# Exponentials per head out of PSUM with their sums, token copies by DMA, rotary halves in banks of their own

## What was changed

Exponentials: ScalarE reads the scores straight from banks 6 and 7, one instruction per head, with the negated maximum as bias and the sum as a second output; the subtraction and the sum on VectorE are gone, and the banks are free after the sixteenth exponential. Tokens: four transposes per unit and one copy make a token-major tile, and ten DMA transfers place it in window order for both halves of the partitions. Rotary: the columns of the weights are reordered so that a bank holds one half of every head; VectorE has two products per bank, not three. The product `ms` has one buffer. The hardware loops are written out, all counts are constants, and the joint weights are built inside the turn.

```diff
--- before.py
+++ after.py
-XD_SLOTS = TILES * WT + 2
-XD_USE = 3
-XD_USES = XD_SLOTS // XD_USE
-XD_FIRST_USED = ((0, 1), (2, 3), (4,), (5,))
-XPAD = 3 * W
-
-
+MOVES = 10
...
+        def run_turns(turn):
+
+            for v in range(-1, UNITS + 1):
+                turn(Turn(v))
...
+            def move_tokens(k, off):
+
+                if k.unit(off) is None:
+                    return
+                ring_emptied(sp, k, "y", off * TILES - 1, 2, 3)
+                ring_emptied(sp, k, "xt", off, 0)
+                for r in range(0, P, 2 * W):
+                    sp.dma_start(x_win[r:r + W, 1:TILES, 0, :], x_tok[P - W:P, 0:TILES - 1, :]).then_inc(S["x_moved"], 16)
+                    sp.dma_start(x_win[r + W:r + 2 * W, :, 0, :], x_tok[0:W, :, :]).then_inc(S["x_moved"], 16)
+                    for i in range(1, WT):
+                        sp.dma_start(x_win[r:r + 2 * W, :, i, :], x_tok[W * (i - 1):W * (i + 1), :, :]).then_inc(S["x_moved"], 16)
...
         @block.tensor
...
-                c = XPAD + t * P
+                c = t * P
                 for n in range(n0, n1):
-                    i = t * 4 + n
-                    wait(pe, S["prod_ready"], g * 4 + (n - PROJ_GAP[i] + 1))
-                    mm(ps[:, PROJ_BANK[i], :], xsa[:, c:c + P], wqk[:, n * 512:(n + 1) * 512], start=True, stop=True).then_inc(S["qk_full"], 1)
-
-            def window_tokens(k, off, i0, i1):
-
+                    wait(pe, S["prod_ready"], g * 4 + n - 2)
+                    mm(ps[:, (g * 4 + n) % 3, :], xsa[:, c:c + P], wqk[:, n * 512:(n + 1) * 512], start=True, stop=True).then_inc(S["qk_full"], 1)
+
+            def token_major(k, off):
 
                 if k.unit(off) is None:
                     return
-                if i0 == 0:
-                    pe.wait_ge(S["xsa_ready"], k.v + off + 1)
-                for i in range(i0, i1):
-                    bank, full = ring_take(k, ("xd", off, i))
-                    for j in range(XD_USE):
-                        c = (XD_USE * i + j) * W
-                        last = tr(bank[:, j * P:(j + 1) * P], xsa[:, c:c + P], ident)
-                    last.then_inc(full, 1)
+                pe.wait_ge(S["xsa_ready"], k.v + off + 1)
+                bank, full = ring_take(k, ("xt", off, 0))
+                for t in range(TILES):
+                    last = tr(bank[:, t * P:(t + 1) * P], xsa[:, t * P:(t + 1) * P], ident)
+                last.then_inc(full, 1)
 
             def to_features(k, off, i0, i1):
...
-                if k0 == 0:
-                    needed = [("p", off, 0), ("p", off, 1)] + [x for x in RING if x[:2] == ("xd", off // TILES) and x[2] in XD_FIRST_USED[t]]
+                if k0 == 0 and t == 0:
+                    pe.wait_ge(S["x_moved"], (k.v + off // TILES + 1) * (MOVES * 16))
                 for n in range(k0, k1):
-                    bank, full = ring_take(k, ("y", off, n), *(needed if n == 0 else []))
+                    bank, full = ring_take(k, ("y", off, n), *([("p", off, 0), ("p", off, 1)] if n == 0 else []))
                     wp, e = n // 2, n % 2
+                    rows = slice(64 * e, 64 * e + 64)
                     for i in range(2):
-                        wi = 2 * wp + i
-                        last = mm(bank[:, i * 256:(i + 1) * 256], xd[64 * e:64 * e + 64, t * WT + wi + 2 * (1 - e), :],
-                                  pT[64 * e:64 * e + 64, :, W * wi:W * wi + W], start=True, stop=True)
+                        w = 2 * wp + i
+                        last = mm(bank[:, i * 256:(i + 1) * 256], x_win[rows, t, w, :], pT[rows, :, W * w:W * w + W], start=True, stop=True)
                     last.then_inc(full, 1)
...
+            def build_joint(k, j):
+
+                if k.unit(0) is None or k.unit(0)[1]:
+                    return
+                if j == 0:
+                    pe.wait_ge(S["mw_loaded"], k.unit(0)[0] * 32 + 32)
+                taken = [ring_take(k, ("m", 0, 2 * j + e)) for e in range(2)]
+                for i in range(4):
+                    p = 4 * j + i
+                    for e, (bank, full) in enumerate(taken):
+                        last = mm(bank[:, i * D:(i + 1) * D], wv_s[64 * e:64 * e + 64, p, :], wo_s[64 * e:64 * e + 64, p, :],
+                                  start=True, stop=True)
+                        if i == 3:
+                            last.then_inc(full, 1)
...
-                window_tokens(k, 0, 2, 3)
-                attention_out(k, 0, 1)
-                window_tokens(k, 0, 3, 4)
-                attention_out(k, 1, 9)
+                attention_out(k, 0, 9)
                 to_features(k, 1, 0, 1)
                 attention_out(k, 9, 12)
                 to_features(k, 1, 1, 2)
                 attention_out(k, 12, 13)
                 proj(k, 3, 0, 1)
                 attention_out(k, 13, 16)
+                build_joint(k, 0)
                 to_features(k, 1, 2, 4)
                 proj(k, 3, 1, 2)
+                build_joint(k, 1)
                 local_scores(k, 1, 0)
                 probs_to_keys(k, 0, 0, 1)
-                window_tokens(k, 0, 4, 5)
                 local_scores(k, 1, 1)
-                window_tokens(k, 0, 5, 6)
                 to_features(k, 2, 0, 1)
                 probs_to_keys(k, 0, 1, 2)
                 to_tokens(k)
...
-            def build_m(k, l):
...
         @block.scalar
...
-                g, heads = k.count(off), slice(n * 8, n * 8 + 8)
+                g, heads, half = k.count(off), slice(n // 2 * H, n // 2 * H + H), slice(n % 2 * E // 2, (n % 2 + 1) * E // 2)
                 act.wait_ge(S["qk_full"], g * 4 + (n + 1))
-                wait(act, S["ss_ready"], (g - 1) * 2 + n // 2 + 1 if not isinstance(g, int) or g else 0)
-                fn(sq[:, heads, :].rearrange("p h e -> p (h e)"), ps[:, PROJ_BANK[off % TILES * 4 + n], :],
+                wait(act, S["ss_ready"], (g - 1) * 2 + n // 2 + 1)
+                fn(sq[:, heads, half], ps[:, (g * 4 + n) % 3, :].rearrange("p (h e) -> p h e", e=E // 2),
                    ACT.Square).then_inc(S["sq_ready"], 1)
 
-            def window_tokens(k, off, i0, i1):
+            def token_major(k, off):
 
                 if k.unit(off) is None:
                     return
-                for i in range(i0, i1):
-                    bank, free = ring_read(act, k, ("xd", off, i))
-                    fn(xd[:, XD_USE * i:XD_USE * (i + 1), :].rearrange("p w d -> p (w d)"), bank[:, 0:XD_USE * P], ACT.Copy).then_inc(free, 1)
+                wait(act, S["x_moved"], (k.v + off) * (MOVES * 16))
+                bank, free = ring_read(act, k, ("xt", off, 0))
+                fn(x_tok[:, :, :].rearrange("p t d -> p (t d)"), bank, ACT.Copy).then_inc(free, 1)
...
-                act.wait_ge(S["sc_used"], k.count(off) + 1)
-                fn(sm[:, :, :], sm[:, :, :], ACT.Exp).then_inc(S["p_ready"], 1)
+                g = k.count(off)
+                act.wait_ge(S["negm_ready"], g + 1)
+                wait(act, S["rinv_ready"], g)
+                wait(act, S["pn_ready"], g)
+                for h in range(2 * PAIRS):
+                    last = fn(sm[:, h, :], ps[:, 6 + h // PAIRS, h % PAIRS * 2 * W:(h % PAIRS + 1) * 2 * W], ACT.Exp,
+                              bias=negm[:, h:h + 1], accum_out=psum_[:, h:h + 1])
+                last.then_inc(S["sc_used"], 1)
...
                 features(k, 0, 1, 4)
                 squares(k, 2, 0)
                 probs(k, -1, 0, 2)
-                weighed(k, -1, 0, 4)
+                weighed(k, -1, 0, 2)
+                exps(k, 0)
+                weighed(k, -1, 2, 4)
                 squares(k, 2, 1)
                 attention_exp(k)
-                window_tokens(k, 0, 2, 3)
                 squares(k, 2, 2)
-                window_tokens(k, 0, 3, 4)
                 squares(k, 2, 3)
-                exps(k, 0)
                 features(k, 1, 0, 1)
                 squares(k, 3, 0)
-                features(k, 1, 1, 4)
+                features(k, 1, 1, 2)
+                joint(k, 0, 2)
+                features(k, 1, 2, 4)
+                joint(k, 2, 4)
                 squares(k, 3, 1)
                 shift_middle(k)
                 probs(k, 0, 0, 1)
-                window_tokens(k, 0, 4, 6)
                 features(k, 2, 0, 1)
                 probs(k, 0, 1, 2)
                 tokens(k)
...
                 shift_input(k, 1)
                 weighed(k, 0, 2, 4)
                 normed(k)
-                probs(k, 1, 0, 2)
+                probs(k, 1, 0, 1)
+                exps(k, 2)
+                probs(k, 1, 1, 2)
                 squares(k, 4, 0)
                 weighed(k, 1, 0, 2)
                 gates(k, 0)
...
                 squares(k, 4, 1)
                 gates(k, 2)
                 squares(k, 4, 2)
-                exps(k, 2)
                 features(k, 3, 0, 1)
                 squares(k, 4, 3)
                 features(k, 3, 1, 2)
...
                 features(k, 3, 2, 4)
                 squares(k, 5, 0)
```

(177 more changed lines are left out.)

58 lines of the change are left out of this document (32 added, 26 removed).

## The computation

```python
x = L0_attn_x                      # (4, 512, 128), float32
xn = layernorm(x)
x = x + mla_attention(xn) + stack(xn)
# mla_attention, as the reference computes it: scores between the 16 heads of one token
att = softmax(einsum('bthd,btgd->bthg', rope(q), rope(k)) / sqrt(8)); out = einsum('bthg,btgd->bthd', att, v) @ Wout + bout

def stack(x):                      # 6 layers, 16 heads of 64, windows of 32 tokens
    for i in range(6):
        x = attn_layer(shift_tokens(x), ...) + x
        x = ffn_layer(shift_tokens(x), ...) + x

def attn_layer(x, Wqkv, qs, ksc, Wo):
    q, k, v = heads(x @ Wqkv)
    q, k = l2norm(q) * qs, l2norm(k) * ksc
    q = q * cos * scale + rotate_half(q) * sin * scale
    k = k * cos / scale + rotate_half(k) * sin / scale
    # every window sees itself and the window before it, 64 keys
    sim = einsum('bhwie,bhwje->bhwij', q, look(k)) * 8
    out = einsum('bhwij,bhwje->bhwie', softmax(where(mask, -inf, sim)), look(v))
    return out @ Wo

def ffn_layer(x, g, b, W1, b1, W2, b2):
    a, gate = split(layernorm(x) * g + b) @ W1 + b1
    return a * gelu(gate) @ W2 + b2
```

## The kernel as it stood

| quantity | value |
|---|---|
| median of 3 runs | 1856.83 us (1855.52 to 1858.43) |
| the profiled execution | 1861.73 us, span 1859.9 us |
| TensorE matmuls busy | 1729.8 us, 93% |
| VectorE busy | 1555.2 us, 84% |
| ScalarE busy | 1091.2 us, 59% |
| GpSimd busy | 1154.6 us, 62% |
| chain that ended last | TensorE 76%, VectorE 13%, issue 5%, GpSimd 2% |
| maxima, subtraction, sums on VectorE (lines 1013, 1015, 1025), 96 each | 116.8, 117.5, 116.3 us |
| rotary products on VectorE (lines 975, 980) | 384 of 677 ns, 768 of 413 ns |

### One profiled run, no edit

The page is one execution under the profiler, slowest core; times in us unless marked ns, Lnnn a source line. Parts: engine busy times, 40 slices in busy tenths (PEclk is TensorE's granted clock), DMA queues, the critical chain, the costliest instruction groups (busy, mean ns, idle before and its releaser), DMA issues.

```text
span 1859.9 us, 51381 instructions
## 1 busy us (share of the span) xinstructions
PE 1729.8 (93%) x19280; PEld 1018.1 (55%) x19280; DVE 1555.2 (84%) x3401; ACT 1091.2 (59%) x1936; POOL 1154.6 (62%) x543
## 2 busy tenths in 40 slices
PE   3899999989999998999997999999999999999986
PEld 1555555545555554555554555555565555565552
DVE  5979999969999986899996899998797788788852
ACT  1647566555665664656655566566576576576561
POOL 2766677656766765667774676776565575665640
PEclk9999999989999998999998999999999999999998
DMA  3000001000001000000100000010000010000001
GB/s 110 2 2 2 0 1 47 2 17 2 1 0 32 17 1 17 2 0 1 47 2 18 2 1 0 2 47 2 16 2 0 1 47 2 14 2 0 1 2 45
DMA packets 23040, 23.58 MB, mean 13 GB/s; under 512 B 2080, under 2 KB 20160, under 8 KB 22080
## 3 DMA queue, kind: packets, MB, share of 16 engines
q1 hardware_dynamic: 22848, 20.99, 3.8%
HBM read 19.93 MB, written 1.05 MB: 11 GB/s over the span
## 4 chain that ended last, share of the span: by engine, by line
PE 76%; DVE 13%; issue 5%; POOL 2%; DMA 1%; ACT 1%; DVEq 0%; POOLq 0%; ACTq 0%; SPq 0%
PE banks L394 16%; PE banks L497 16%; PE banks L482 11%; PE banks L421 7%; PE banks L534 7%; PE banks L451 5%; PE banks L467 4%; PE banks L546 4%; PE banks L407 2%; DVE oraw L953 2%; POOL pn L1211 1%; DVE ss L990 1%; PE banks L445 1%; DVE ms L980 1%; PE banks L634 1%
## 5 line engine op out<-in xcount | busy, mean ns | idle before, releaser
L1201 POOL TENSOR_TENSOR rot<-rot,ny 128x1024 f32<-128x1024 f32 x192 | 365.3, 1903 | 297.0 <-DVE ny L870 290.6
L1191 POOL TENSOR_TENSOR rot<-rot,ms 128x1024 f32<-128x1024 f32 x192 | 453.7, 2363 | 58.0 <-DVE ms L980 58.0
L394 PE MATMUL banks<-wqk,xsa 128*128 128x512 f32 x768 | 410.6, 628 | 19.3 <-DMA wqk<-in_wqkv 13.5
L975 DVE TENSOR_TENSOR rot<-banks,tab 128x512 f32<-128x512 f32 x384 | 259.9, 677 | 114.3 <-ACT sq L696 99.8
L497 PE MATMUL banks<-yT,mh 128*128 128x512 f32 x768 | 349.7, 594 | 0.0
L1211 POOL TENSOR_TENSOR pn<-sm,rinv 128x1024 f32<-128x1024 f32 x96 | 182.7, 1903 | 244.3 <-DVE rinv L1027 232.6
L741 ACT ACTIVATE yT<-banks 128x512 f32<-128x512 f32 x384 | 210.3, 594 | 176.7 <-PE banks L482 175.5
L696 ACT ACTIVATE sq<-banks 128x512 f32<-128x512 f32 x384 | 229.2, 600 | 131.9 <-PE banks L394 131.9
L980 DVE TENSOR_TENSOR ms<-banks,tab 128x256 f32<-128x256 f32 x768 | 285.7, 413 | 0.0
L482 PE MATMUL banks<-pT,xd 64*128 64x256 f32 x1536 | 254.9, 412 | 4.5 <-issue 2.4
L421 PEld LDWEIGHTS banks<-consts,rot 128*128 128x128 f32 x1536 | 180.8, 142 | 114.7 <-issue 102.3
(11 more groups left out here) (105 smaller groups left out, 2112.6 us busy)
## 6 DMA issues: line engine op xcount, KB each, us to landing
wqk<-in_wqkv SPq DMA_DIRECT2D x6, 1024.0 KB, 5.1
wv_s<-in_wvt SPq DMA_DIRECT2D x6, 512.0 KB, 6.2
wo_s<-in_wo SPq DMA_DIRECT2D x6, 512.0 KB, 7.4
w_s<-in_w SPq DMA_DIRECT2D x6, 341.0 KB, 3.1
w_s<-in_w SPq DMA_DIRECT2D x6, 192.0 KB, 3.0
out<-rot SPq DMA_DIRECT2D x4, 256.0 KB, 2.5
qk_vec<-in_qks SPq DMA_DIRECT2D x6, 128.0 KB, 3.1
tab_base<-in_ftab SPq DMA_DIRECT2D x1, 512.0 KB, 3.5
```

The lines of the kernel that those rows point to most:

```text
L394: mm(ps[:, PROJ_BANK[i], :], xsa[:, c:c + P], wqk[:, n * 512:(n + 1) * 512], start=True, stop=True).then_inc(S["qk_full"], 1)
L975: nc.vector.tensor_tensor(rot[:, t % 2, heads, :], src, tab[:, 2 * s, t, :].unsqueeze(1).to_broadcast([P, 8, E]), ALU.mult)
L1191: g.tensor_tensor(rot[:, off % 2, heads, :], rot[:, off % 2, heads, :], ms[:, off % 2, heads, :], ALU.add).then_inc(S["join_done"], 1)
L1201: g.tensor_tensor(rot[:, off % 2, heads, :], rot[:, off % 2, heads, :], ny[:, off % 2, heads].unsqueeze(2).to_broadcast([P, H, E]), ALU.mu ...
```

## On the chip

Slower: a run takes 22.1% more time than it did.

The changed kernel takes 2268.4 us (2266.3 to 2272.3, 4 runs) against 1857.6 us before: ratio 1.221, 95% interval 1.219 to 1.224. The mean granted clock of TensorE fell from 0.971 to 0.887.

A forecast was written before the change was run, and what follows sets the result against it. The prediction took TensorE to bound the kernel, busy 93% of the span. It summed 1857 - 80 (transposes and gaps) + 216 (TensorE standing) = 1993 us, likeliest 1995 us, range 1810 to 2180 us.

The forecast's parts named there:

- TensorE bounds the kernel, and VectorE's relief brings little: Whole kernel: TensorE's matmuls busy 93% of the span, VectorE 84%, ScalarE 59%; work taken from VectorE brings little by itself.
- The token transposes are worth 58 us, the gaps up to 25 more, about -80: TensorE's path: 336 of 432 token transposes go, 58 us; straight-line program and later joint weights may return up to 25 us.
- Sixteen exponentials take at least 4.6 us per tile, and the banks come free 5.8 us or more after the scores: ScalarE: about 286 ns per 64 columns, 4.6 us per tile before sum read-outs; score banks free after maxima and all sixteen.
- ScalarE gains at least 280 us: ScalarE's work over 96 tiles: at least 440 - 102 - 55 = 280 us more, to about 74% busy.
- Copies for the ring stand behind the block: ScalarE's new order: copies that free TensorE's ring of banks stand behind the exponentials, with a copy of 0.6 us.
- TensorE stands 1 to 4 us at each of four tiles of a turn, 9 us more per turn, 216 us in all: TensorE waiting for score banks and copies: 1 to 4 us per tile, about 9 us x 24 turns = 216 us.
- The other side: Exponentials stay at 4.6 us, relieved VectorE delivers early, no bank is waited for: about 1790 us; chance of faster 0.25.

## Afterwards

### Why the prediction was wrong

It had the direction and the wait, and missed the size: 1995 us forecast with a range to 2180, 2268.4 measured. The main cause of the loss is that sixteen exponentials, each with a read-out of its sum, stand in one piece of 4.85 us in ScalarE's fixed order ahead of copies that TensorE waits for. TensorE stands 296 us more, and after its stands it runs for a while at half clock, which makes its matmuls 175 us longer. With the exponentials and their places put back and everything else kept, the kernel took 1795.1 us; so they cost 473 us, and the other parts gained 61.5 us.

All kernels together, with TensorE's busy time, the rest of the span, and the mean granted clock. "Places" are the two places in ScalarE's order, ahead of copies, to which the change moves the exponentials of two of a turn's four tiles:

| kernel | time, us | busy | span less busy | clock |
|---|---|---|---|---|
| before | 1857.6 | 1729.8 | 130.1 | 0.971 |
| the change without its exponentials and places | 1795.1 | 1669.2 | 125.5 | 0.976 |
| one exponential at the new places | 1891.5 | 1690.6 | 193.4 | 0.970 |
| sixteen exponentials there, no sums | 2088.8 | 1774.7 | 312.1 | 0.931 |
| sixteen with sums: the change | 2268.4 | 1844.4 | 421.4 | 0.887 |
| new exponentials and places alone in the kernel before | 2305.6 | 1875.4 | 428.4 | 0.904 |
| the change, scores copied to SBUF first, so that the score banks come free early | 2375.9 | 1871.8 | 504.0 | 0.870 |
| the same, exponentials at the two earlier places | 2130.5 | 1834.4 | 299.3 | 0.904 |

- *TensorE bounds the kernel, and VectorE's relief brings little.* Right: VectorE went from 1555 to 1323 us of work and TensorE waited for ScalarE instead.
- *The token transposes are worth 58 us, the gaps up to 25 more, about -80.* Nearly right: 61.5 us. The transposes fell from 74.3 to 15.7 us of busy time, 58.6 us, so the gaps, the ten transfers per unit and the single buffer for `ms` come to a gain of 3 us together; they were not taken apart.
- *Sixteen exponentials take at least 4.6 us per tile, and the banks come free 5.8 us or more after the scores.* The sum came out by luck: a block is 4.85 us, with the maxima of 1.22 us 6.1 us. Without sums a head follows every 0.20 us (block of 3.38 us), where the prediction took the whole length of a row, 0.29 us, for the step from one to the next; the read-out, for which it had no term, adds the other 1.47 us.
- *ScalarE gains at least 280 us.* Right: it went from 1091.2 to 1407.7 us, 316.5 us more.
- *Copies for the ring stand behind the block.* Right. TensorE waited 260.5 us for such copies in the changed kernel and 59.9 us for unread score banks. With the score banks freed early, but the block in the same place and 5.41 us long, the kernel took 2375.9 us; with the same instructions in another order 2130.5 us. What the held banks cost by themselves stays open.
- *TensorE stands 1 to 4 us at each of four tiles of a turn, 9 us more per turn, 216 us in all.* This step failed in its size. The stand grew by 421.4 - 125.5 = 296 us against the rest alone, 12.3 us per turn, 80 us more than forecast. The number of stands was right: the waits for ScalarE's copies and for the score banks are 88, 3.7 per turn. But they are 3.6 us long in the mean, where 9 us over four tiles is 2.25. Both the place and the length of the block count. Even with one exponential, the two places ahead of copies cost 96.4 us, with ScalarE standing 87 us for VectorE's part. A block of 3.38 us there cost 197 us more, and the sums 179.5 us. With all blocks at the places of the kernel before and 5.41 us long, the time was still 335 us over that with single exponentials.
- *No term for TensorE's clock.* This is the larger miss. The same 18944 matmuls were busy for 1844.4 us instead of 1669.2, 175 us more. Busy time times granted clock, added up over stretches of 0.5 us, is 1629 us in the changed kernel and 1638 us in the rest alone: the work is the same, and the clock is what made it longer. In the trace TensorE stands 2.92 us up to 959.44 us and is granted 0.57 from 960 to 964 us, where the kernel without the stand has 1.00. The Trainium skill, TensorE: Matmul & The Clock Gate, section on HAM oscillation, describes a matmul kernel that stands for its data and starts each next stretch throttled; the trace agrees, with 0.57 behind this stand.
- *The other side: VectorE's relief lets no bank be waited for, 1790 us.* That did not happen in any kernel with sixteen exponentials; 1795.1 us came only with one.

With the measured terms the prediction's sum closes: 1857 - 61.5 + 296 + 175 = 2267 us, against 2268.4. Of the 275 us between 1993 and 2268 the clock is 175, the longer stands 80, and the transposes and gaps 18. With the stands put right alone the sum is 2073 us and still in the range; the missing term for the clock carried it out.

In steps from kernel to kernel the loss is -61.5 us for the rest, +96.4 for the places, +197.3 for sixteen instead of one, and +179.5 for the sums. The order of the steps matters: on the kernel before, the exponentials with their places cost 448 us, in the changed one 473 us.

### What to carry to other kernels

Work moved to an engine that is 59% busy is not free if that engine works in a fixed order and also frees the buffers of the bounding engine: look at what stands behind the new work in its order, and at when the bounding engine needs it. The same instructions differed by 245 us with the place of two blocks, and sixteen instructions with read-outs in place of one cost 335 us with no place changed. When an estimate says that TensorE will stand a few microseconds again and again, look in the trace at its granted clock after such a stand and add it: here it came to 0.6 us for every microsecond of standing (175 / 296), and in the other kernels, against the same 1795.1 us kernel, to between 0.3 (21 / 68, one exponential at the new places) and 0.95 (165 / 174, the kernel of 2130.5 us).

### What the runs showed of the hardware

- A read-out of a sum has a row of its own, 185 to 300 ns here, but it overlaps its neighbours: it stretches the step from one 128x64 exponential to the next from 0.20 to 0.29 us. Adding the groups of exponentials and read-outs gives 8.8 us per tile where the timeline has 4.85. The Trainium skill, ScalarE: Activation LUTs, section on what ACT_TABLE_LOAD costs, gives 280 ns + 0.833 ns per element for an instruction with a bias operand, and an overlap of about 93 ns back to back. An estimate from that page of the Trainium skill is 333 - 93 = 240 ns per head; the trace has 0.20 us without sums (3.38 us for sixteen), and the measurement decides.
- The same exponentials with sums took longer out of SBUF than out of the score banks in PSUM, 5.41 against 4.85 us for sixteen.
- After four stands of TensorE of 2.9 to 4.7 us, in a stretch of 100 us of the changed kernel, its granted clock was at or near the lower level and then back at 1.00. After the stand up to 959.44 it was 0.62 and 0.52 in the two stretches of 2 us from 960 to 964 us. At the stand up to 941.83 it fell before the stand was over: 0.51, 0.50, 0.50 and 0.79 from 940 to 948 us.
